# Reordering one attention stage: softmax ahead of key and value ranges, ranges in two batches, key diagonals on another engine

**Profile.** The page is one execution under the profiler, slowest core; times in us unless marked ns, Lnnn a source line. Parts: engine busy times, 40 slices in busy tenths (PEclk is TensorE's granted clock), DMA queues, the critical chain, the costliest instruction groups (busy, mean ns, idle before and its releaser), DMA issues.

```text
span 441.3 us, 8850 instructions
## 1 busy us (share of the span) xinstructions
PE 392.1 (89%) x3494; PEld 324.5 (74%) x3494; DVE 333.6 (76%) x728; ACT 203.6 (46%) x351; POOL 195.9 (44%) x201
## 2 busy tenths in 40 slices
PE   6988988888978999897788489999899899999996
PEld 3665766677956888775567468998688788878985
DVE  5579888889974666479999799996577978745435
ACT  3346565656743343351421445444734554644521
POOL 2024233335424677840664487873317434850220
PEclk9898989899998999999999689999999999999999
DMA  8501111101144325010000000004000000000001
GB/s 307 223 26 42 52 49 44 45 1 44 28 170 174 117 96 122 17 42 1 0 2 0 0 1 0 3 1 168 0 2 1 1 1 0 1 0 1 2 1 48
DMA packets 6519, 20.24 MB, mean 46 GB/s; under 512 B 968, under 2 KB 1224, under 8 KB 6224
## 3 DMA queue, kind: packets, MB, share of 16 engines
q1 hardware_dynamic: 6480, 19.70, 12.8%
HBM read 19.13 MB, written 0.56 MB: 45 GB/s over the span
## 4 chain that ended last, share of the span: by engine, by line
PE 45%; DVE 33%; POOL 8%; issue 7%; ACT 5%; DMA 1%; DVEq 0%; POOLq 0%; ACTq 0%
PE ps L1416 9%; PE ps L197 6%; PE ps L198 5%; PE ps L191 4%; PE ps L1116 4%; PE ps L193 4%; PE ps L192 4%; DVE den L1545 2%; DVE qB L1621 2%; POOL stg L338 2%; POOL rs L326 2%; DVE prob L1539 2%; PE ps L1238 2%; DVE mx L1537 1%; POOL qbd L443 1%
## 5 line engine op out<-in xcount | busy, mean ns | idle before, releaser
L1416 PEld LDWEIGHTS ps<-q1s,hid 128*128 128x128 f32 (+1 forms) x512 | 63.8, 190 | 9.1 <-issue 4.5
L1416 PE MATMUL ps<-q1s,hid 128*128 128x128 f32 (+1 forms) x512 | 66.4, 277 | 1.3 <-DVE hid L2039 1.3
L2052 DVE SCALAR_TENSOR_TENSOR hid<-ps,msc,act 128x512 f32<-128x512 f32 x56 | 41.8, 749 | 30.6 <-PE ps L1416 24.5
L854 ACT ACTIVATE act<-ps,msc 128x512 f32<-128x512 f32 x56 | 38.2, 687 | 53.6 <-PE ps L198 51.8
L197 PE MATMUL ps<-xh,w13T 128*128 128x512 f32 x112 | 49.2, 439 | 3.7 <-ACT act L854 1.3
L198 PE MATMUL ps<-xl,w13T 128*128 128x512 f32 x112 | 44.1, 394 | 0.0
L332 POOL TENSOR_TENSOR prob<-prob,rden 128x512 f32<-128x512 f32 x24 | 24.7, 1043 | 41.0 <-DVE rden L1547 41.0
L503 POOL TENSOR_TENSOR room<-room,hid 128x512 f32<-128x512 f32 x14 | 17.9, 1275 | 54.3 <-DVE hid L2039 54.2
L389 POOL TENSOR_TENSOR hid<-hid,room 128x512 f32<-128x512 f32 x22 | 29.7, 1356 | 21.8 <-DVE hid L1717 10.5
L546 ACT ACTIVATE prob<-prob 128x512 f32<-128x512 f32 x26 | 16.3, 626 | 40.8 <-DVE prob L1934 23.1
L1717 DVE TENSOR_TENSOR hid<-act,ps 128x512 f32<-128x512 f32 x22 | 15.1, 686 | 22.3 <-ACT act L694 17.5
(11 more groups left out here) (263 smaller groups left out, 1049.2 us busy)
## 6 DMA issues: line engine op xcount, KB each, us to landing
room<-gates_dram SPq DMA_DIRECT2D x10, 512.0 KB, 4.7
stg<-wm_dram SPq DMA_DIRECT2D x8, 448.0 KB, 4.0
wst<-w_dram SPq DMA_DIRECT2D x8, 257.0 KB, 3.1
st<-wm_dram SPq DMA_DIRECT2D x4, 448.0 KB, 4.6
st<-wl_dram SPq DMA_DIRECT2D x1, 1280.0 KB, 9.4
room<-gu_dram SPq DMA_DIRECT2D x1, 1152.0 KB, 5.2
cT<-ctx_dram SPq DMA_DIRECT2D x2, 512.0 KB, 6.2
room<-d_dram SPq DMA_DIRECT2D x1, 704.0 KB, 6.4
```

The lines of the kernel that those rows point to most:

```text
L854: nc.scalar.activation(act[:, c, :], bank(c), ACT.Silu, scale=msc[:, g:g + 1]).then_inc(s["m_act"], 1)
L1416: ins = T.matmul(ps[:, 6 + c, P * t:P * t + P], hid[r, c, P * t:P * t + P], w2T[r, m, :], start=(m == lo and t == 0), stop=(m == hi), skip ...
L2052: V.scalar_tensor_tensor(hid[:, c, :], bank(2 + c), msc[:, g:g + 1], act[:, c, :], ALU.mult, ALU.mult).then_inc(s["m_up"], 1)
```

**Timings so far.**

| what | value |
|---|---|
| median of three executions | 442.11 us |
| profiled execution, its span | 443.07 us, 441.3 us |
| TensorE matmul busy over the span | 392.1 us (89%) |
| VectorE busy over the span | 333.6 us (76%) |
| ScalarE, GpSimd busy | 203.6 us (46%), 195.9 us (44%) |
| chain that ended last, by engine | PE 45%, DVE 33%, POOL 8%, issue 7%, ACT 5% |
| VectorE busy in 212 to 306 us | 85.22 of 94 us |
| TensorE busy in 240 to 248 us | 2.25 of 8 us |
| seven small operations on the first 8 ranges (VectorE) | three at 215.58 to 216.18, four at 217.54 to 218.67 us |

**Task.**

```python
def qgroup(w):                      # groups of 128 values
    wmax, wmin = max(w2, -1), min(w2, -1)
    scales = clip(wmax - wmin, 1e-05, None) / QMAX
    base = clip(round(-wmin / scales), 0.0, QMAX)
    return (clip(round(w2 / scales) + base, 0.0, QMAX) - base) * scales
...
k = qgroup(k)
q = q * cos + rot_half(q) * sin
k = k * cos + rot_half(k) * sin
v = qgroup(v)
scores = einsum('bhqd,bhkd->bhqk', q, k) / sqrt(HD)
scores = where(causal, scores, NEG)
attn = softmax(scores, axis=-1)
o = einsum('bhqk,bhkd->bhqd', attn, v)
h = hidden_states + o @ qgroup(w_o).T
```

**Modification.** On VectorE, unit 2's subtraction and unit 1's sum are placed in front of `raw_range(1)`; `raw_range(2)` goes behind the sine and cosine of unit 5's first part. The statistics of the 24 remaining groups are made in two batches, 16 and 8. On ScalarE the first eight key diagonals are written by `first_diagonals`, which GpSimd wrote before, and roundings are reordered (`ROUNDS` gives each its place). TensorE gets six matmuls of zeros after `unit_turn(1)`.

```diff
+        ROUNDS = ((0, 0, 0), (0, 0, 1), (1, 0, 0), (0, 1, 0), (1, 0, 1), (0, 1, 1), (1, 1, 0), (1, 1, 1))
 # GpSimd
-            def scale_diagonals(c, h):
-                pool.wait_ge(s["q_stats"], 2 + c)
+            def scale_diagonals(h):
+                pool.wait_ge(s["q_stats"], 3)
 ...
-            scale_diagonals(0, 0)
             rotate_add(0, 0)
-            scale_diagonals(0, 1)
             rotate_add(0, 1)
 ...
-            scale_diagonals(1, 0)
             unit_normalise(1)
+            scale_diagonals(0)
+            rotate_add(4, 0)
             values_real(0, 0)
-            rotate_add(4, 0)
             rotate_add(4, 1)
 # ScalarE
-                sc.wait_ge(s["q_stats"], 2 if (c, v) == (0, 0) else 3)
+                sc.wait_ge(s["q_stats"], 2 if (c, v) == (0, 0) else 4 if (c, v) == (1, 1) else 3)
+            def first_diagonals(h):
+                for t in range(4):
+                    g = kv_group(0, 0, t, h)
+                    nc.scalar.activation(k_scale[:, 4 * h + t, :], ident, ACT.Copy,
+                                         scale=qs["scale"][:, g:g + 1]).then_inc(s["k_diag_act"], 1)
             kv_raw(1)
+            first_diagonals(0)
             kv_raw(2)
             kv_round(0, 0, 1)
+            first_diagonals(1)
             keys_turned(0, 0)
             unit_exp(0)
             keys_turned(0, 1)
             unit_exp(1)
+            unit_attT(0)
             unit_exp(2)
+            unit_attT(1)
             kv_round(1, 0, 0)
+            kv_round(0, 1, 0)
             kv_round(1, 0, 1)
-            kv_round(0, 1, 0)
-            unit_attT(0)
             keys_turned(1, 0)
+            unit_exp(3)
             kv_round(0, 1, 1)
-            unit_attT(1)
-            unit_exp(3)
 # TensorE
             unit_turn(1)
+            pe.wait_ge(s["q_round"], 20 + 8)
+            keep_busy(6, 6)
             rotate(4, 1, (1,))
 # VectorE
             unit_sum(0)
-            raw_range(1)
-            raw_range(2)
             rotate(3, 1)
             unit_top(2)
-            row_scales(8, 32, 18, 3)
             unit_minus(2)
             unit_sum(1)
-            row_bounds(8, 32)
+            raw_range(1)
+            row_scales(8, 24, 16, 3)
+            unit_top(3)
+            row_bounds(8, 24)
             rotate(4, 0)
             keys_clip(1, 0)
             values_clip(0, 0)
             keys_made(1, 0)
-            unit_top(3)
+            unit_minus(3)
             rotate(4, 1)
             unit_sum(2)
             rotate(5, 0)
-            unit_minus(3)
+            raw_range(2)
             rotate(5, 1)
             unit_sum(3)
+            row_scales(24, 32, 18, 4)
             unit_top(4)
+            row_bounds(24, 32)
+            unit_minus(4)
             values_clip(0, 1)
-            unit_minus(4)
             keys_clip(1, 1)
```

More of the change, by code:

```diff
@@ L182, in build @@
             "x_proj", "x_act", "x_dve", "q_stats", "q_round", "q_clip", "q_deq", "w_turn", "w_act", "w_dve",
-            "w_rot", "kv_ps", "kv_raw", "k_clip", "v_clip", "v_deq", "k_diag", "k_mul", "k_turn", "k_act",
+            "w_rot", "kv_ps", "kv_raw", "k_clip", "v_clip", "v_deq", "k_diag", "k_diag_act", "k_mul", "k_turn", "k_act",
             "r_ps", "r_q1", "r_q2", "r_q",
@@ L425, in _ @@
             rstd(3)
-            def scale_diagonals(c, h):
-                pool.wait_ge(s["q_stats"], 2 + c)
+            def scale_diagonals(h):
+                pool.wait_ge(s["q_stats"], 3)
                 for t in range(4):
-                    g = kv_group(c, 0, t, h)
-                    nc.gpsimd.tensor_scalar(k_scale[:, 4 * (2 * c + h) + t, :], ident, qs["scale"][:, g:g + 1], None,
+                    g = kv_group(1, 0, t, h)
+                    nc.gpsimd.tensor_scalar(k_scale[:, 4 * (2 + h) + t, :], ident, qs["scale"][:, g:g + 1], None,
                                             ALU.mult).then_inc(s["k_diag"], 1)
@@ L467, in _ @@
             rotate_add(3, 1)
-            scale_diagonals(1, 0)
             unit_normalise(1)
+            scale_diagonals(0)
+            rotate_add(4, 0)
             values_real(0, 0)
-            rotate_add(4, 0)
             rotate_add(4, 1)
             unit_normalise(2)
-            scale_diagonals(1, 1)
+            scale_diagonals(1)
             rotate_add(5, 0)
@@ L1212, in turn_keys @@
                 u = 2 * c + h
-                pe.wait_ge(s["k_diag"], 4 * u + 4)
+                pe.wait_ge(s["k_diag" if c else "k_diag_act"], 4 * h + 4)
                 pe.wait_ge(s["k_mul"], u + 1)
@@ L1882, in keys_clip @@
                 for t in range(4):
-                    dve.wait_ge(s["q_round"], 20 + 4 * (2 * c + h) + t + 1)
+                    dve.wait_ge(s["q_round"], 20 + 4 * ROUNDS.index((c, 0, h)) + t + 1)
                     clip(kv_group(c, 0, t, h), s["k_clip"])
@@ L1888, in values_clip @@
                 for t in range(4):
-                    dve.wait_ge(s["q_round"], 20 + 16 + 4 * (2 * c + h) + t + 1)
+                    dve.wait_ge(s["q_round"], 20 + 4 * ROUNDS.index((c, 1, h)) + t + 1)
                     clip(kv_group(c, 1, t, h), s["v_clip"])
```

**Estimate beforehand.** VectorE was taken to bind, with TensorE mostly waiting for it. Terms 2.5 + 0.5 + 0.7 - 1.6 - 0.4 gave 1.7 us gained, with up to 2 us more possible: 440.0 us predicted, range 437.4 to 442.2.

**Outcome.** Slower: a run takes 1.0% more time than it did.

| | before | after |
|---|---|---|
| median of 11 executions | 441.85 us | 445.98 us |
| lowest to highest | 439.61 to 443.36 us | 442.96 to 448.62 us |
| ratio after to before | | 1.0101 (95% interval 1.0078 to 1.0125) |
| span of the profiled execution | 441.3 us | 444.6 us |
| attention in the trace, from layer 2's first `x_tok` update to `hs` | 203.62 to 290.32: 86.70 us | 200.39 to 293.68: 93.29 us |

The change made the kernel slower by 1.0%. The two traces differ by 6.59 us in the attention and by 3.3 us in the span: the trace after came to the attention 3.2 us earlier, through layers that the change does not touch, where the trace before shows a granted clock of 0.93 to 0.94 from 40 to 100 us and the trace after 1.00. Stretches of the attention are therefore counted from its own start, as the table bounds it: 203.62 us before, 200.39 us after.

What follows compares the result with a forecast made beforehand.

Steps and rivals of the forecast that it cites:

- Unit 3's scores would wait only for GpSimd's addition, to about 244 us: Before unit 3's scores: with unit 2's subtraction ending near 243 instead of 248.4, TensorE's 6.25 us pause shrinks to some 2 us.
- VectorE would gain the 2.51 us wait and half a microsecond at the next rotated query: VectorE's waits for rotated queries after TensorE's long pause: 2.51 us and a further half microsecond saved.
- The sum: Whole attention: gains of 2.5, 0.5 and 0.7 us less costs of 1.6 and 0.4 give 1.7 us saved.
- the path to a slower time: Second half's keys: TensorE waits again, about 3 us, its clock falls there, added operations stay; about 443.5 us.
- Up to 2 us more: Second half of the attention: TensorE, packed there, may turn its earlier start into up to 2 us of extra gain.
- The second batch, 1.6 us: VectorE's list: seven small added operations cost about 1.6 us, judged by 0.6 + 1.1 us for the first eight ranges.
- The 0.7 us set against it: VectorE's subtraction of the ranges, which took 0.92 us: about 0.7 us gained.
- The diagonals on ScalarE, 0.39 us each: Before the first keys' copy at 225.66 us: four diagonals push it and unit 0's scores back by about 0.4 us.

**Why the prediction was wrong.**

The main cause, shown: the change gives TensorE two new pauses in which it waits for VectorE, 3.75 us before the second half's first keys and 2.98 us before unit 5's scores. Behind each it works at 1.2 instead of 2.4 GHz, and VectorE, which sets the pace, then waits for its products. With matmuls of zeros in these two pauses and in that of 1.87 us before unit 1's scores, and nothing else changed, the kernel took 440.39 us instead of 445.98, a ratio of 0.9996 to the kernel before, run beside it, instead of 1.0101. Filling the first of the two alone brought the ratio to 1.0050, filling the second alone to 1.0052, so each costs about half.

- **Unit 3's scores would wait only for GpSimd's addition, to about 244 us, and TensorE would keep its clock there**: right at that place. The pause shrank from 6.25 to 0.69 us, and the scores took 1.89 us, full clock. Counted from the attention's start they began at 42.0 us, where 244 us would be 40.4, because the clock had fallen earlier in this trace, behind unit 1's scores. With all pauses filled they began at 39.4 us, 1.25 us after the work before them, and it was GpSimd's addition that they waited for.
- **VectorE would gain the 2.51 us wait and half a microsecond at the next rotated query**: this step failed. The sum took two waits away and put new ones at nothing; they stood only in the path to a slower time. TensorE runs ahead by as much as its first pause shrank, but VectorE's list is no shorter, and TensorE waits for it again further on. The new waits of VectorE were 1.94 us behind the second half's keys and 2.83 us behind unit 5's scores. In all it waited 9.2 us for TensorE in the trace of the changed kernel against 4.2 before, and 1.7 with the pauses filled; 3.15 of the 9.2 lie behind unit 1's scores and are no fixed part of the loss. Moving the softmax of unit 2 alone shows the same: a pause came back as 6.95 us one step later, with half clock already just ahead of it and then behind it, and the kernel took 440.51 us (ratio 0.9992).
- **Up to 2 us more, if TensorE, packed in the second half, turned its earlier start into time**: wrong. The second range (2.3 us) and the second batch stand between unit 4's maximum and subtraction and the work before them, so unit 5's scores, which wait for that subtraction, became the second new pause. It was not foreseen at all.
- **The strongest way to a slower time, about 3 us of waiting for the second half's keys with the clock lost there, 443.5 us**: the mechanism was right and the pause measured 3.75 us. It was one of two, and its 443.5 us was left outside the range. About 1 us of the pause was in no term: the eight clips ahead of these keys took 3.25 us, against 2.22 before, with an addition of GpSimd beside them.
- **The second batch, 1.6 us** (0.6 + 1.1 is 1.7): its seven operations took VectorE from 263.88 to 266.44 us with a maximum of 0.6 us among them, 2.0 us. The 0.7 us set against it, where the subtraction of the ranges took 0.92 us, came (0.18 us), but the second batch's own subtraction took 0.70. In all VectorE was busy 1.4 us longer in the attention, 81.79 against 80.37 us. A rival theory had this longer list as the cause. With the changed list and the clock full the loss was gone, so it is not.
- **The diagonals on ScalarE, 0.39 us each, four of them ahead of the first keys' copy, 0.4 us of delay**: wrong in sign, too small to matter. All eight stand ahead of that copy and cost 0.32 us each, and still the copy came 0.45 us earlier, counted from the attention's start, because the keys were clipped sooner: four clips took 1.12 us instead of the 2.20 beside GpSimd's addition and diagonals (one small operation before them took 1.15 us, until GpSimd's addition was done). With the diagonals alone moved to ScalarE the kernel took 441.00 us, ratio 0.9994.
- **The sum of 1.7 us, at full clock**: with the pauses filled the traced attention was 1.25 us shorter than before, 85.45 against 86.70 us. The device time does not show it (0.9996, 0.9975 to 1.0017). The kernel before with its one pause filled came out no worse, 439.79 us and 85.38 us of attention, so whether the order is worth anything at full clock stays open.

The Trainium skill's page "TensorE: Matmul & The Clock Gate" says, in the section "What's actually happening", that a monitor halves the array's clock according to recent activity, that there are only two levels, and that the monitor runs free of the kernel. The traces agree on the levels: 1.89 and 3.51 us for the same sixteen matmuls. They also fit a monitor that runs free of the kernel: directly behind the same pause of 1.87 us the clock was half in the trace of the changed kernel without fillers, and full when one of the two later pauses was filled, which alters nothing up to there.

**What to carry to other kernels.**

Where one engine sets the pace, an earlier start of another engine's work is not time gained: follow that engine's list to the next place where it waits, and price the pause there at both clock levels. When moved work breaks one long wait of TensorE into several, look for half clock behind each and, if a bank is free, fill the pauses with matmuls that nothing waits for, all of them: filled singly, a pause can hand its low clock to the next. In the kernel before, whose single long pause cost VectorE a wait of 2.51 us, filling it gained 1.0 us, and TensorE fell to half clock behind a later pause of 2.52 us.

**What the runs showed of the hardware that was not expected.**

- The cost of a pause was not its length. With the clock kept, the pauses of 3.75 and 2.98 us cost nothing that the device time shows (0.9996); with the clock lost behind them, 1.01% of the time, some 4.5 us.
- Pauses of 2.52, 2.98 and 3.75 us had half clock behind them in all four traces that have one of them open, at once or up to 1.4 us later. Shorter ones went either way. The 1.87 us before unit 1's scores stands open in seven traces: in one the clock was half directly behind it, in the kernel before with a filler it fell some 2 us later without a wait of VectorE, and in five it stayed full. A pause of 1.25 us before unit 3's scores stands in four: with the move of unit 2's softmax alone the clock fell some 2 us behind it, with fillers in the changed kernel it stayed full, three times.
- Four clips of 128x128 on VectorE took 2.20 us with GpSimd adding and writing diagonals beside them, and 1.12 us with GpSimd idle. The first row is of the kernel before, the second of the changed kernel, the third of the kernel before with the diagonals alone moved to ScalarE, which shows that GpSimd's work makes the difference:

```profile
218.70 2.20 DVE L1579 TENSOR_SCALAR st<-st,q_lo,q_hi 128x128 f32<-128x128 f32 x4
...
216.10 1.12 DVE L1590 TENSOR_SCALAR st<-st,q_lo,q_hi 128x128 f32<-128x128 f32 x4
...
215.86 1.11 DVE L1586 TENSOR_SCALAR st<-st,q_lo,q_hi 128x128 f32<-128x128 f32 x4
```

  The eight clips ahead of the second half's keys went the other way, 2.22 us before and 3.25 after, where an addition of GpSimd fell beside them:

```profile
254.06 2.22 DVE L1579 TENSOR_SCALAR st<-st,q_lo,q_hi 128x128 f32<-128x128 f32 x8
...
248.98 3.25 DVE L1590 TENSOR_SCALAR st<-st,q_lo,q_hi 128x128 f32<-128x128 f32 x8
...
249.21 1.28 POOL L445 TENSOR_TENSOR qbd<-q1s,q2s 128x512 f32<-128x512 f32 x1 [0.80 <-DVE q1s L1929]
```

  The Trainium skill's page "SBUF — State Buffer", section "Who interferes with whom", says that such operations can share a port with GpSimd that only one of the two holds at a time. These rows agree with it; that the port is the reason, no run here isolates.
